# Two attention layers in 128 steps: maximum tiles set ahead of the other lane's scores, dealt by a table, and values of one or two steps at a time

## The chip, the cores and the metric

The kernel runs on all eight cores of one Trainium2 chip. Each core computes one of the batch's eight sequences, and no core waits for another. The metric is the time of one execution in device microseconds of the slowest core.

## What is computed

Two attention layers follow each other on a query x (512 rows of 256) and a context (1024 rows of 256), with 16 heads of 16 columns. The second quantizes its weights to three values.

```python
# layer 0, for one batch
Q, K, V = x @ Wq.T + bq, ctx @ Wk.T + bk, ctx @ Wv.T + bv      # 16 heads of 16
attn = softmax(Q @ K.T / 4)                                     # 512 x 1024 per head
x1 = layernorm((attn @ V) @ W_o.T + b_o + x) * gamma + beta
# layer 1
xn = layernorm(x1) * g + b
q, k, v = xn @ quant(Wq).T + bq, ctx @ quant(Wk).T + bk, ctx @ quant(Wv).T + bv
out = x1 + (softmax(q @ k.T / 4) @ v) @ quant(Wo).T + bo
# quant(W): clip(round(W / mean|W|), -1, 1) * mean|W|
```

## The kernel before

The work is cut into 128 steps. A step is one block of 128 keys for one group of four heads and half of the queries (256). Eight steps make a group G (all 1024 keys); four groups make a unit (all heads); the four units are layer 0 with its two query halves and layer 1 with its two.

A step s has three parts on TensorE. `scores(s)` multiplies a block of keys with the queries of four heads: two heads lie in the upper 64 rows of the operands and two in the lower 64 (the lanes i), so there are four matmuls of 64 rows and 256 columns, in the order head pair j, then lane i. ScalarE turns the result into `probs` with one exponential. `values(s)` multiplies them with the values, four heads beside each other in column groups of 32, into `po`; in the trace each of these four matmuls stands as two records.

The softmax needs each query's maximum before its scores. So for each group there are 16 maximum tiles `("max", G, j, qb, kh, i)`: one matmul of 64 rows and 512 columns into one of three banks of `ring`, which VectorE reduces to one number per row (L978). They run one to two groups ahead of the scores that use them. When 16 are there, VectorE joins them (L962, L963, L966), TensorE transposes them (`maxT`, L634), ScalarE copies them (L862) and a DMA on SP's queue puts them into spare rows of `q_stack`, so that the scores come out with the maximum subtracted.

The other work of TensorE goes through the same three banks: projections of keys, queries and values (`k`, `q1`, `v`), the output projection (`o`), the transposed x (`xnT`), a bias (`bo`) and the mean of the weights (`gam`). A matmul into a bank waits until the item three places ahead in the ring has been emptied by VectorE or ScalarE.

Nothing schedules this at run time. `plan_items()` writes out one list `PLAN[s]` per step from tables of numbers: `TILES_OF` says how many maximum tiles a step gets, `K1_STEPS`, `V1_STEPS` and others in which step other items stand. TensorE then takes `AHEAD[s]` items of the list before the scores and some, up to `BEFORE_VALUES[s]`, before the values, and the rest behind. All engines follow the same list in order. Before, a pair of steps reads: two tiles, scores of s, scores of s+1, two tiles, values of s-2 and s-1 (joint values). `place_max` and `place_attn` on SP's queue are issued in a fixed step of each group, after that step's waits.

## Time and profile before

| | |
|---|---|
| median of three runs | 277.84 us (276.55 to 279.98) |
| profiled execution | 278.42 us, its span 276.6 us |
| spans of the cores | 271.6 to 276.6 us |
| TensorE, VectorE, ScalarE busy in the span | 87%, 75%, 60% |

The span goes from the first to the last instruction of the slowest core, core 4; the 1.8 us between it and the time lie around the program. The engines overlap, so their shares don't add up. Step 0's exponential starts at 42.4 us of the span and step 127's at 265.3.

### The profile page before, as it was taken

To read this page: it belongs to the slowest core of one execution; us is meant where nothing else is said; L and a number is where in the kernel's file an instruction comes from. 1 tells how busy PE (TensorE), PEld (TensorE's weight loads), DVE (VectorE), ACT (ScalarE), POOL (GpSimd) and SP (SyncE) were. 2 spreads that over 40 slices of the span, in tenths; PEclk is the share of its full clock that TensorE was granted. 3 is DMA by queue.
4 is the path that set the end of the run, shared out by engine and by line. 5 is a ranking of instruction groups with operands and counts; after the bars stand their busy time and mean duration, and the time that the engine had idled before them with its cause. 6 is when DMAs were issued, how large, how long until landed. Compare 5 with 4: busy or idle time off the path is not lost.

```text
span 276.6 us, 6802 instructions; the slowest of 8 cores (271.6 to 276.6 us)
## 1 busy us (share of the span) xinstructions
PE 240.4 (87%) x2082; PEld 142.0 (51%) x2082; DVE 207.5 (75%) x384; ACT 166.6 (60%) x217; POOL 80.5 (29%) x83
## 2 busy tenths in 40 slices
PE   7789789799979997979898898888889998999883
PEld 7545566455454553534584554544544554645441
DVE  6767847667769889897839789897877889786034
ACT  3434228656766674575875675566664767577950
POOL 8362890236583494052011000042122000100100
PEclk9899979779999999997999999998988999999995
DMA  6682369000754710000030000000130000010101
GB/s 181 209 226 61 65 193 200 4 2 11 168 151 100 152 32 13 2 12 5 11 117 23 20 4 20 2 11 8 39 104 5 14 11 18 7 49 14 39 2 39
DMA packets 11113, 16.21 MB, mean 59 GB/s; under 512 B 4280, under 2 KB 7608, under 8 KB 11080
## 3 DMA queue, kind: packets, MB, share of 16 engines
q1 hardware_dynamic: 10012, 13.09, 19.3%
q0 software_dynamic: 624, 1.64, 1.8%
q10 hardware_dynamic: 444, 1.06, 1.1%
q8 instruction: 19, 0.31, 0.5%
q14 instruction: 14, 0.11, 0.1%
HBM read 4.79 MB, written 0.52 MB: 19 GB/s over the span
## 4 chain that ended last, share of the span: by engine, by line
PE 55%; DVE 18%; issue 14%; ACT 5%; DMA 5%; POOL 1%; DVEq 1%; ACTq 0%; POOLq 0%; SPq 0%
PE ring L626 18%; PE po L753 15%; DVE negmax L978 13%; PE ps L730 6%; PE ps L578 5%; PE ring L586 4%; PE ring L598 3%; DMA late<-w_qkv 3%; PE ring L634 1%; ACT probs L919 1%; DMA q_stack<-q_split 1%; DVE stats L943 1%; ACT full L822 1%; PE ps L658 1%; DVE nm L962 1%
## 5 line engine op out<-in xcount | busy, mean ns | idle before, releaser
L978 DVE TENSOR_REDUCE negmax<-ring 128x1 f32<-128x512 f32 x256 | 160.7, 683 | 34.6 <-PE ring L626 34.2
L919 ACT ACTIVATE probs<-ps 128x1024 f32<-128x1024 f32 x128 | 125.1, 1022 | 48.0 <-PE ps L730 47.9
L626 PE MATMUL ring<-k_stack,q_stack 64*128 64x512 f32 x256 | 90.9, 483 | 20.2 <-DVE negmax L978 15.1
L626 PEld LDWEIGHTS ring<-k_stack,q_stack 64*128 64x128 f32 x256 | 38.4, 191 | 62.7 <-issue 61.2
L753 PE MATMUL po<-probs,vx 128*32 128x256 f32 x768 | 53.8, 400 | 0.0
L730 PE MATMUL ps<-q_stack,k_stack 64*128 64x256 f32 x512 | 49.3, 296 | 2.4 <-ACT probs L919 1.7
L730 PEld LDWEIGHTS ps<-q_stack,k_stack 64*128 64x128 f32 x512 | 42.6, 195 | 9.4 <-issue 7.0
L753 PEld LDWEIGHTS po<-probs,vx 128*32 128x32 f32 x768 | 20.7, 112 | 20.7 <-issue 12.8
L1229 POOL TENSOR_TENSOR attn<-attn,dens 128x256 f32<-128x256 f32 x5 | 3.6, 727 | 72.1 <-DMA dens<-dinv 72.1
L753 PE MATMUL po<-probs,k_split 128*32 128x256 f32 x256 | 18.0, 401 | 0.0
L1174 POOL TENSOR_TENSOR rstd<-var,mhalf 128x2 f32<-128x2 f32 x4 | 2.9, 714 | 46.6 <-DVE var L948 46.6
L862 ACT CAST nm_t<-ring 8x256 fp32r<-8x256 f32 x16 | 5.7, 358 | 15.0 <-PE ring L634 15.0
L1020 DVE RECIPROCAL dens<-dens 128x64 f32<-128x64 f32 (+1 forms) x12 | 6.0, 523 | 8.3 <-DMA dens<-o_raw 8.3
L962 DVE TENSOR_TENSOR nm<-negmax 128x8 f32<-128x8 f32 x16 | 7.9, 492 | 4.3 <-DVE negmax L978 4.1
L598 PE MATMUL ring<-wo,attn 128*128 128x256 f32 x32 | 9.5, 433 | 1.3 <-DVE attn L1039 1.2
L885 ACT COPY o_raw<-po 128x256 f32<-128x256 f32 x16 | 6.0, 373 | 7.2 <-PE po L753 6.8
L753 PEld LDWEIGHTS po<-probs,k_split 128*32 128x32 f32 x256 | 6.9, 112 | 6.6 <-issue 3.4
L598 PEld LDWEIGHTS ring<-wo,attn 128*128 128x128 f32 x32 | 6.0, 205 | 4.5 <-issue 4.0
L822 ACT ACTIVATE full<-ring,cols,gam 128x512 f32<-128x512 f32 (+1 forms) x8 | 5.1, 668 | 5.2 <-PE ring L586 3.9
L634 PE MATMUL ring<-cols,nm_parts 128*8 128x128 f32 x32 | 6.7, 296 | 1.7 <-DVE negmax L978 1.4
L446 POOL DMA_DIRECT2D q_stack<-q_split x6 | 3.3, 555 | 15.9 <-DVE q_split L423 15.9
L603 PE MATMUL ring<-ones 128*128 128x128 f32 x44 | 6.6, 324 | 1.5 <-DVE ones L1067 1.5
(119 smaller groups left out, 217.0 us busy)
## 6 DMA issues: line engine op xcount, KB each, us to landing
k_stack<-k_split SPq DMA_DIRECT2D x12, 256.0 KB, 3.7
k_stack<-k_split_next SPq DMA_DIRECT2D x9, 256.0 KB, 4.4
q_stack<-q_split SPq DMA_DIRECT2D x9, 128.0 KB, 2.6
attn<-o_raw SPq DMA_DIRECT2D x15, 64.0 KB, 2.0
q_stack<-q_split_next POOLq DMA_DIRECT2D x3, 256.0 KB, 5.6
q_stack<-q_split POOLq DMA_DIRECT2D x6, 128.0 KB, 2.6
dens<-dinv SPq DMA_DIRECT2D x20, 32.0 KB
probs<-ctxT SPq DMA_DIRECT2D x1, 512.0 KB, 4.0
```

The source lines that it names most:

```text
L578: mm = nc.tensor.matmul(dst, a, b, start=(n + c == 0), stop=(n + c == len(pairs) + NC - 2))
L586: mm = nc.tensor.matmul(dst, a, b, start=(c + part == 0), stop=(c + part == NC))
L598: return nc.tensor.matmul(dst[:, 0:D], attn[:, c, P * qb:P * qb + P], wo[:, u // 2, c, :], start=(c == 0), stop=(c == NC - 1))
L603: nc.tensor.matmul(dst[:, 0:P], ones[:], ones[:], start=True, stop=True)
L626: mm = nc.tensor.matmul(dst, q_stack[lane, 2 * g + j, at:at + P], k_stack[l][lane, 2 * g + j, BANK * kh:BANK * kh + BANK], start=True, sto ...
L634: mm = nc.tensor.transpose(dst[0:2 * GH, P * qb:P * qb + P], nm_parts[:, G % 2, qb].rearrange("p k h -> p (k h)").bitcast(F32), eye)
L730: mm = nc.tensor.matmul(ps[:, s % 2, i, HQ * j:HQ * j + HQ], k_stack[l][lane, 2 * g + j, P * kb:P * kb + P], q_stack[lane, 2 * g + j, HQ * ...
L753: mm = nc.tensor.matmul(po[HROWS * h:HROWS * h + VCOLS, :], v[:, h, :], probs[:, s % PROBS, HQ * h:HQ * h + HQ], start=(kb == 0), stop=(kb ...
L822: op = nc.scalar.activation(full_of(item)[:, cs], src[:, cs], ACT.Identity, bias=bias_qk[:, l, m, c:c + 1], scale=gam[:, m:m + 1] if l == ...
L919: nc.scalar.activation(probs[:, s % PROBS, :], ps[:, s % 2].rearrange("p i n -> p (i n)"), ACT.Exp, scale=SCALE).then_inc(probs_ready, 1)
L962: nc.vector.tensor_tensor(whole, first, second, ALU.min).then_inc(max_joined, 1)
L978: nc.vector.tensor_reduce(negmax[:, G % 2, kh, col:col + 1], src, AX.X, ALU.max, negate=True).then_inc(vector_emptied, 1)
```

## The change

Three things change in the code. In `scores` the four matmuls are ordered by lane instead of by head pair, and up to two items of the plan are handed in: each stands ahead of the two matmuls of the lane that a maximum tile doesn't use. `VALUES_AFTER` is read from a table `VALUES_TAKEN` that says for each step how many steps' values it computes, none, one or two. And all tables of the order have new numbers: tiles per step from zero to four, other items in other steps, 9 warming matmuls for 22, three single ones elsewhere.

```diff
-WARMING = 22
+WARMING = 9
-V0_STEP = 2
+V0_STEP = 5
-AHEAD = "20" * 64
+AHEAD = '22221242222212222222422222221222222222212222122222221222222212222222122222221422222212222221122222221222342212222222101223221222'
+VALUES_TAKEN = '00020202020202020211111111111111110202020202020202020202020202020202020202021111111111111111111111111111111102020202020202020202'
-TILES_OF = ("22222222222222222222222222222222",
+TILES_OF = ("30222223303223112424022223131232",
...
-K1_STEPS = (10, 11, 17, 18)
-V1_STEPS = (51, 51, 51, 53)
-QUANT_STEPS = (5, 13, 21, 29)
-RES_STEP = 18
+K1_STEPS = (10, 13, 16, 21)
+V1_STEPS = (51, 51, 51, 51)
+QUANT_STEPS = (4, 10, 23, 25)
+RES_STEP = 6
...
-PLACE_ATTN = 2
-PLACE_MAX = 2
+PLACE_ATTN = 1
+PLACE_MAX = 6
...
-VALUES_AFTER = {s: ([s - 3, s - 2] if s % 2 == 1 else []) if PAIRED else [s - 2] for s in range(2, STEPS)}
+VALUES_AFTER = {s: range(sum(map(int, VALUES_TAKEN[:s])), sum(map(int, VALUES_TAKEN[:s + 1]))) for s in range(STEPS)}
...
-            def scores(s):
+            def scores(s, items):
...
-                for j in range(2):
-                    for i in range(LANES):
-                        lane = slice(LROWS * i, LROWS * i + LROWS)
+                last = 1 - items[0][5] if items and items[0][0] in ("max", "dif") else 0
+                for n, i in enumerate((last, 1 - last)):
+                    for item in items[n:n + 1]:
+                        fill(item)
...
+                    lane = slice(LROWS * i, LROWS * i + LROWS)
+                    for j in range(2):
                         mm = nc.tensor.matmul(ps[:, s % 2, i, HQ * j:HQ * j + HQ],
...
-                for item in items[:ahead]:
+                for item in items[:max(ahead - 2, 0)]:
                     fill(item)
-                scores(s)
+                scores(s, items[max(ahead - 2, 0):ahead])
```

TensorE in steps 94 and 95 before (L626 are maximum tiles, L730 scores, L753 values):

```order
L626 MATMUL ring<-k_stack,q_stack 128x512 x2
L730 MATMUL ps<-q_stack,k_stack 128x256 x8
L626 MATMUL ring<-k_stack,q_stack 128x512 x2
L753 MATMUL po<-probs,k_split 32x256 x8
```

TensorE in the same two steps after (L627 tiles, L734 scores, L757 values):

```order
L627 MATMUL ring<-k_stack,q_stack 128x512
L734 MATMUL ps<-q_stack,k_stack 128x256 x2
L627 MATMUL ring<-k_stack,q_stack 128x512
L734 MATMUL ps<-q_stack,k_stack 128x256 x2
L757 MATMUL po<-probs,k_split 32x256 x4
L627 MATMUL ring<-k_stack,q_stack 128x512
L734 MATMUL ps<-q_stack,k_stack 128x256 x2
L627 MATMUL ring<-k_stack,q_stack 128x512
L734 MATMUL ps<-q_stack,k_stack 128x256 x2
L757 MATMUL po<-probs,k_split 32x256 x4
```

Each tile now stands ahead of two scores, and the eight value matmuls of two steps are four behind each step.

TensorE around steps 49 to 54 before (L586 are layer 1's projections, first of queries, then of values; L634 transposes the maxima):

```order
L586 MATMUL ring<-x_hl,w_hl 128x256 x8
L626 MATMUL ring<-k_stack,q_stack 128x512 x2
L730 MATMUL ps<-q_stack,k_stack 128x256 x8
L626 MATMUL ring<-k_stack,q_stack 128x512 x2
L753 MATMUL po<-probs,vx 32x256 x8
L586 MATMUL ring<-w_hl,ctx_hl 128x256 x24
L730 MATMUL ps<-q_stack,k_stack 128x256 x8
L634 MATMUL ring<-cols,nm_parts 8x128 x2
L586 MATMUL ring<-w_hl,ctx_hl 128x256 x8
L753 MATMUL po<-probs,vx 32x256 x8
L626 MATMUL ring<-k_stack,q_stack 128x512 x2
```

TensorE from step 51's values on after:

```order
L757 MATMUL po<-probs,vx 32x256 x8
L587 MATMUL ring<-w_hl,ctx_hl 128x256 x32
L627 MATMUL ring<-k_stack,q_stack 128x512 x2
L734 MATMUL ps<-q_stack,k_stack 128x256 x4
L627 MATMUL ring<-k_stack,q_stack 128x512
L635 MATMUL ring<-cols,nm_parts 8x128 x2
L627 MATMUL ring<-k_stack,q_stack 128x512
L734 MATMUL ps<-q_stack,k_stack 128x256 x2
L627 MATMUL ring<-k_stack,q_stack 128x512
L734 MATMUL ps<-q_stack,k_stack 128x256 x2
L757 MATMUL po<-probs,vx 32x256 x8
```

All four value projections now stand in one row, and steps 52 and 53, which had no maximum tile, have them.

SP's queue of DMAs after the first loads, before (L461 places maxima, L497 and L503 a group's output, L485 copies keys of layer 1, L534 loads the residual):

```order
L461 DMA q_stack<-nm_t 4x2x256
L497 DMA dinv<-o_raw 16x1x64
L503 DMA attn<-o_raw 64x256
L461 DMA q_stack<-nm_t 4x2x256
L485 DMA k_stack<-k_split_next 32x2x1024 x6
L534 DMA res<-x 128x4x256
```

The same place after (one line number higher):

```order
L462 DMA q_stack<-nm_t 4x2x256
L535 DMA res<-x 128x4x256
L498 DMA dinv<-o_raw 16x1x64
L504 DMA attn<-o_raw 64x256
L462 DMA q_stack<-nm_t 4x2x256
L498 DMA dinv<-o_raw 16x1x64
L504 DMA attn<-o_raw 64x256
L486 DMA k_stack<-k_split_next 32x2x1024 x3
L462 DMA q_stack<-nm_t 4x2x256
L486 DMA k_stack<-k_split_next 32x2x1024 x3
```

The residual's load moves from behind the key copies to behind the first placing of maxima.

## Rows read from the trace of the kernel before

**Rows 1.** The page's first section, busy time of each engine

```profile
PE 240.4 (87%) x2082; PEld 142.0 (51%) x2082; DVE 207.5 (75%) x384; ACT 166.6 (60%) x217; POOL 80.5 (29%) x83
```

**Rows 2.** Waits of the whole span (who <- for whom: us, times, longest)

```profile
DVE negmax L978 <- PE ring L626: 34.2, 42, 4.1
...
PE ring L626 <- DVE negmax L978: 15.1, 41, 1.3
...
PE ps L730 <- ACT probs L919: 1.7, 4, 0.6
```

**Rows 3.** In order of time, steps 112 to 114 (start, length, engine, line)

```profile
246.95 0.50 PE L626 MATMUL ring<-k_stack,q_stack 64*128 64x512 f32 x2
247.06 0.66 PEld L730 LDWEIGHTS ps<-q_stack,k_stack 64*128 64x128 f32 x8
247.29 0.64 PE L730 MATMUL ps<-q_stack,k_stack 64*128 64x256 f32 x8
247.56 2.48 DVE L978 TENSOR_REDUCE negmax<-ring 128x1 f32<-128x512 f32 x4 [0.35 <-PE ring L626]
...
247.77 0.39 PE L626 MATMUL ring<-k_stack,q_stack 64*128 64x512 f32 x1
...
248.39 0.47 PE L626 MATMUL ring<-k_stack,q_stack 64*128 64x512 f32 x1 [0.23 <-DVE negmax L978]
...
248.79 1.07 PE L753 MATMUL po<-probs,vx 128*32 128x256 f32 x16
...
249.79 0.50 PE L626 MATMUL ring<-k_stack,q_stack 64*128 64x512 f32 x2
...
250.40 2.48 DVE L978 TENSOR_REDUCE negmax<-ring 128x1 f32<-128x512 f32 x4 [0.36 <-PE ring L626]
```

**Rows 4.** In order of time, steps without maximum tiles

```profile
260.13 4.04 ACT L919 ACTIVATE probs<-ps 128x1024 f32<-128x1024 f32 x4
...
260.58 1.07 PE L753 MATMUL po<-probs,k_split 128*32 128x256 f32 x16
...
262.69 1.07 PE L753 MATMUL po<-probs,k_split 128*32 128x256 f32 x16
```

**Rows 5.** Stretches: length, busy us (x) of PE, PEld, DVE, ACT, POOL; clock

```profile
41.50:58.60 17.10, 15.28 (x121) 9.44 (x122) 11.60 (x24) 11.17 (x18) 4.41 (x3) 0.82 0.38 84
72.00:87.90 15.90, 13.75 (x131) 8.01 (x127) 11.44 (x22) 10.04 (x12) 9.42 (x8) 1.00 0.59 140
99.70:115.10 15.40, 13.05 (x124) 7.35 (x121) 13.71 (x27) 8.49 (x11) 6.66 (x6) 1.00 0.03 10
131.80:149.00 17.20, 16.11 (x149) 11.06 (x149) 11.52 (x23) 12.46 (x22) 1.66 (x3) 1.00 0.19 59
162.30:176.70 14.40, 13.07 (x125) 7.51 (x122) 13.06 (x28) 8.46 (x10) 0.00 (x0) 1.00 0.03 11
193.20:209.60 16.40, 14.23 (x121) 8.23 (x121) 11.89 (x24) 9.34 (x13) 4.12 (x6) 0.90 0.20 62
```

**Rows 6.** In order of time, two groups of maxima that waited

```profile
131.33 1.29 DVE L978 TENSOR_REDUCE negmax<-ring 128x1 f32<-128x512 f32 x2 [1.60 <-PE ring L626]
...
144.64 3.68 DVE L978 TENSOR_REDUCE negmax<-ring 128x1 f32<-128x512 f32 x6 [4.11 <-PE ring L626]
```

**Rows 7.** Groups of instructions by line, busy us and mean ns of one

```profile
L753 PE MATMUL po<-probs,vx 128*32 128x256 f32 x768 | 53.8, 400 | 0.0
...
L730 PEld LDWEIGHTS ps<-q_stack,k_stack 64*128 64x128 f32 x512 | 42.6, 195 | 9.4 <-issue 7.0
```

**Rows 8.** In order of time, values at the lower clock

```profile
123.98 1.92 PE L753 MATMUL po<-probs,vx 128*32 128x256 f32 x16
```

**Rows 9.** Span and mean granted clock of two cores

```profile
core 3: 271.6 us, clock 0.987
core 4: 276.6 us, clock 0.946
```

**Rows 10.** In order of time, the start of TensorE's work

```profile
1.47 6.64 PE L603 MATMUL ring<-ones 128*128 128x128 f32 x44 [1.47 <-DVE ones L1067]
```

More of the change, by code:

```diff
@@ L93 @@
+V1_STEPS = (51, 51, 51, 51)
+QUANT_STEPS = (4, 10, 23, 25)
+BO_STEPS = (17, 85)
+RES_STEP = 6
+ADD_STEPS = (31, 32, 87, 91)
 COMPACT = ((0, 0), (1, 0), (2, 0), (2, 1), (3, 0))
[L94 to L96 removed]
+COMPACT_INVERT, COMPACT_SPREAD, COMPACT_DIVIDE = (5, 7, 12)
+INVERT_AFTER = {(0, 1): (3, 4, 5, 6), (1, 1): (4, 5, 5, 6), (3, 1): (-8, -7, -5, -5)}
@@ L186 @@
 BY_VECTOR = {item: n for n, item in enumerate([x for x in ORDER if x[0] in BY_VECTOR_KINDS])}
-VALUES_AFTER = {s: ([s - 3, s - 2] if s % 2 == 1 else []) if PAIRED else [s - 2] for s in range(2, STEPS)}
+VALUES_AFTER = {s: range(sum(map(int, VALUES_TAKEN[:s])), sum(map(int, VALUES_TAKEN[:s + 1]))) for s in range(STEPS)}
+assert len(VALUES_TAKEN) == STEPS
+for s in range(STEPS):
+    assert s + 2 - PROBS <= VALUES_AFTER[s].stop <= s
 NORM_STEP = {KB * NG * (u + 1): u for u in range(2)}
@@ L711, in fill @@
                 mm.then_inc(ring_full, 1)
[L713 removed]
+            def scores(s, items):
                 G, kb = s // KB, s % KB
                 g, l, half = G % NG, G // (2 * NG), unit_of(G) % 2
[L716 to L729 removed]
+                last = 1 - items[0][5] if items and items[0][0] in ("max", "dif") else 0
+                for n, i in enumerate((last, 1 - last)):
+                    for item in items[n:n + 1]:
+                        fill(item)
+                    if n == 0 and s < 2:
+                        for m in range(len(START_ITEMS) - START_BANKS, len(START_ITEMS)):
+                            if m % START_BANKS // 2 == s:
+                                wait_emptied(pe, START_ITEMS[m])
+                    elif n == 0:
+                        pe.wait_ge(probs_ready, s - 1)
+                    if n == 0 and kb == 0:
+                        keep_busy(ps[:, s % 2, 0, :], BUSY_PLACED[G])
+                        pe.wait_ge(max_placed[G % 2], (G // 2 + 1) * 16)
+                    lane = slice(LROWS * i, LROWS * i + LROWS)
+                    for j in range(2):
                         mm = nc.tensor.matmul(ps[:, s % 2, i, HQ * j:HQ * j + HQ],
@@ L765, in _ @@
                 first = max(ahead, int(BEFORE_VALUES[s]))
-                for item in items[:ahead]:
+                for item in items[:max(ahead - 2, 0)]:
                     fill(item)
-                scores(s)
+                scores(s, items[max(ahead - 2, 0):ahead])
                 for item in items[ahead:first]:
                     fill(item)
-                for of in VALUES_AFTER.get(s, []):
+                for of in VALUES_AFTER[s]:
                     values(of)
@@ L780, in _ @@
                     project_out(bank, item, c)
-            values(STEPS - 2)
-            values(STEPS - 1)
+            for of in range(VALUES_AFTER[STEPS - 1].stop, STEPS):
+                values(of)
             fill(("dens",))
```

41 lines of the change are left out of this document (14 added, 27 removed).

## The prediction

> **What bounds the kernel now.** I read the page's busy line first, then the waits, then one quiet stretch in order of time, then stretches of the span. The busy line says TensorE 87% and VectorE 75% [rows 1], so neither is full and the question is who waits for whom. The waits answer with a loop: VectorE's tile maxima waited 34.2 us for TensorE's maximum tiles, and the same matmuls waited 15.1 us for VectorE to empty a bank [rows 2].
>
> The quiet stretch shows that loop [rows 3]. Two steps are a pair: four maximum tiles, two scores, two values. The fourth tile starts at 248.39 when VectorE has emptied the first bank; the values follow at 248.79 (0.40 us later) and hold TensorE until 249.79 (1.00 us); the next tile then starts, and VectorE takes it up at 250.40 (0.61 us). VectorE began the previous four at 247.56, so a pair lasts 2.84 us. Of these it works 2.48 us on four tiles (0.62 each) and is idle 0.36. With only three banks its store is empty before the values end. So a quiet pair is neither TensorE's nor VectorE's own work but the path tile, values, tile, maximum.
>
> Without maximum tiles the values start 2.1 us apart (260.58, 262.69) and ScalarE's exponentials run without a break [rows 4]. Over stretches [rows 5], two kinds stand out. Steps 32 to 39 (99.70 to 115.10) and 64 to 71 (162.30 to 176.70) are VectorE's: busy 13.71 of 15.40 and 13.06 of 14.40 us. Steps 0 to 7, 16 to 23, 48 to 55 and 80 to 87 hold projections; there TensorE is idle 1.82, 2.15, 1.09 and 2.17 us, and VectorE starves: 1.60 and 4.11 us before two groups of maxima [rows 6].
>
> **Part 1, maximum tile beside the other half's scores.** Before, tiles stand in pairs of both row halves and so do the scores; both already overlap two and two. The eight scores of a pair of steps take 0.64 us from first start to last end, and the next tile starts 0.48 us after the first of them, 0.12 per two [rows 3]. A pair of tiles is followed by the scores after 0.34 us (246.95 to 247.29). After, four slots of one 512-column tile beside two 256-column scores take about 0.24 each (twice 0.12), 0.96 with all; before, the two pairs' slots are 0.34 and 0.48 and two tiles after the scores some 0.22. That is 1.04 against about 1.06 with its lead-in of 0.10: the reordering alone is worth nothing in TensorE time. Nor does it shorten the quiet loop where two steps' values stay together: the fourth tile still waits for the first bank, its scores (0.24) run beside it, and the values follow 0.40 to 0.45 later. I take 0; the bounds are -0.1 us per pair (a lone tile gets a companion) and +0.45 (first rival). A step with no tile ahead now issues the two scores of one half behind each other: three slots of 0.12 for two, +0.1 us a pair over the six tileless pairs of steps 116 to 127, **+0.6 us**, if ScalarE's run [rows 4] doesn't cover it.
>
> Here the Trainium skill speaks against the change. The trace first: eight score matmuls, four on each half, with loads of their own, end 0.64 us after their start, and their eight loads take 0.66 us, of 195 ns each in the mean [rows 3, 7]. The Trainium skill, TensorE: Matmul & The Clock Gate, section The mechanism, says that a weight load overlaps matmuls in flight only if it is for another row group. By that, each second score of a half would wait, which is the mild form of the first rival; the row speaks against it, since four loads and four matmuls of each half fit in 0.87 us (247.06 to 247.93), less than four times 0.195 and 0.12 behind each other.
>
> **Part 2, values of one step at a time.** Steps 18 to 33 and 76 to 107, 24 pairs, now issue the values of one step in each step. Sixteen value matmul records take 1.00 us to the next tile, and the first starts 0.40 after the tile before it [rows 3]. They run four abreast: 1.07 us for sixteen of 400 ns [rows 7] makes (1.07 - 0.40)/3 = 0.22 per four. One step's values are eight records, two such fours less, and hold 1.00 - 0.44 = 0.56 us. TensorE's step is then 0.10 lead, two slots of 0.24, 0.11 to leave the tiles, and 0.56: 1.25 us, or 2.50 a pair. VectorE needs 2.48, and its three tiles (1.8 us of work) now cover 0.40 + 0.56 + 0.61 = 1.57 us. Its idle 0.36 disappears. I take 2.55 against 2.84, 0.29 a pair. About 18 of the 24 pairs are quiet as in [rows 3]; the others have projections or no tiles: 18 x 0.29 = **-5.2 us**. The bounds are 24 x 0.36 = -8.6 and 0 (second rival: the extra entering and leaving eats it all).
>
> **Part 3, long projections no longer behind values, tiles between.** A key projection stood behind the two steps' values of steps 11 and 17; now only that of step 13 does, with a tile between, though the last value projection of layer zero moves behind those of step 5. The fourth value projection of layer one joins the other three at step 51, with a tile behind it and tiles in steps 52 and 53, where none were. What can be had is at most TensorE's idle time there, 1.82 + 2.15 + 1.09 + 2.17 = 7.2 us [rows 5]; projections themselves remain, and VectorE's 4.11 us of starving stay, as 32 matmuls in a row still stand there. I take a third, **-2.4 us**, bounds 0 and -5.
>
> **Part 4, uneven tiles.** Counted from the table, steps 32 to 39 get 14 tiles for 16 and steps 64 to 71 get 13: five tiles less where VectorE is the bound, 5 x 0.62 = 3.1 us. They come back in steps 48 to 63 (four more), where it starves, but also in steps 96 to 103 (19 for 16), where it is full. Half stays: **-1.5 us**, bounds +1 and -3.
>
> **Part 5, the clock.** At the lower level the same values take 1.92 instead of 1.07 us (123.98) [rows 8]. The cores differ in just this: core 3 at a mean clock of 0.987 needs 271.6 us, core 4 at 0.946 needs 276.6 [rows 9]. If less waiting keeps the clock up, some of these 5 us go; with no row that says how many, I take a third: **-1.5**, bounds +1.7 (one more fall, twice the 0.85 us of these values) and -5.
>
> **Small edits.** 13 fewer warming matmuls: 22 ran from 1.47 for 6.64 us, nearly up to the first projection [rows 10]; I take 0, and if the clock falls by then, up to +1.7, the price just bounded. Three single warming matmuls of 0.15 us (6.64 over 44) lie in waits. On SP the load of the residual moves from step 18 to 6 and waits there for the second quantized weight, with the placing of group 0's outputs, of group 2's maxima and the key copies queued behind; that weight is made by step 12, and the maxima are wanted at step 16, so nothing. Were it later than step 13, the scores of step 16 would wait its whole delay. Placing of maxima is queued earlier in each group and holds up output placings of other groups by no more than their own lead. 0.
>
> **Sum.** +0.6 - 5.2 - 2.4 - 1.5 - 1.5 = -10.0 us. The profiled execution has a span of 276.6 and a time of 278.4; the forecast for such a one is 268.4. It stood 0.6 above the median of the three runs, 277.84, so I give **268.0 us**, 3.5% less.
>
> **The rivals.** First, **slower**: the lone half. A slot of a long tile beside two short scores doesn't overlap as equal pairs do; tile and scores run one after the other, 0.22 + 0.24 for 0.24, +0.22 a slot. The quiet pairs with joint values grow by the slot behind the fourth tile, 0.24, and their TensorE time passes 2.84; the 24 split pairs take 2.50 + 0.88 = 3.4. Of the 58 pairs with tiles the 34 joint ones lose 0.3 each, 10 us, the split ones 3.4 - 2.84 each, 13 us; with these for part 2's gain it gives 268.0 + 5.2 + 23 = 296. If only the second score's load waits (0.1 a slot), it is 34 x 0.1 + 24 x 0.07 = 5.1 for them: 268.0 + 5.2 + 5.1 = 278, no change. From 0.1 us per slot on the change gains nothing. For it speaks that no row shows unequal lengths side by side; against it that the two halves already run beside each other in [rows 3]. 0.08.
>
> Second, **the split values give nothing** (a pair stays near 2.8): 268.0 + 5.2 = 273.2. For it: TensorE's 2.50 and VectorE's 2.48 are so near that every disturbance counts. 0.20.
>
> Third, **the scores come late**: standing behind two waiting tiles, they reach ScalarE in a lump, and what the loop saves turns into waits of the scores for the exponentials (now 1.7 us in all [rows 2]) or of the values: about 277. ScalarE works 60% of the span [rows 1], which speaks against. 0.10.
>
> Fourth, **everything better placed**: part 2 whole (-8.6), part 3 and the clock at -4 each, -1.5, +0.6: 278.4 - 17.5 - 0.4 = 260.5. 0.17. The forecast, 264 to 271.5: 0.45.
>
> **How the numbers follow.** 2% of 277.84 is 5.6 us, about what a measurement of this kernel can tell from no change, so faster is below 272.3. Forecast and fourth rival give 0.62, and half of the second rival (its own spread is 270 to 276) 0.10: 0.72. Within 2%: the rest of the second, the third and the mild form of the first, 0.20. Slower: 0.08. The range runs from 260 to 276.
>
> **What would show it.** Right: in steps 96 to 107 pairs of 2.5 to 2.6 us and no idle VectorE before tiles; in steps 56 to 63 and 110 to 113 pairs of four tiles still near 2.84; one step's values 0.56 us long; steps 32 to 39 under 14 us; fewer falls of the clock. Wrong: a tile and its two scores apart by 0.4 us or more; TensorE waiting for ScalarE by several us; quiet joint pairs of four tiles clearly below 2.84, which would make part 1 worth something I deny it.

## The result and the profile after

The changed kernel takes 271.0 us (median of 4 runs, 269.8 to 272.1), the kernel before 278.1 us beside it (4 runs, 276.6 to 280.0). The ratio is 0.9725, 95% interval 0.9686 to 0.9764: faster by 7.1 us between the medians, by 2.7% in the ratio. In some executions of any of these kernels the cores of one die run at a clearly lower clock and take some per cent longer, and ratios and intervals leave those out. The forecast was 268.0 us in a range of 260 to 276. The profiled execution took 270.7 us, with a span of 268.9 us on its slowest core.

TensorE is now busy 88% of the span and VectorE 75%, about as before. The waits of the changed kernel, core 0, to be laid beside [rows 2]:

```profile
DVE negmax L982 <- PE ring L627: 29.0, 47, 3.5
...
PE ring L627 <- DVE negmax L982: 9.3, 20, 0.9
...
PE ps L734 <- ACT probs L923: 1.7, 5, 0.6
```

VectorE waits 29.0 us for tiles instead of 34.2, and a tile waits 9.3 us for an empty bank instead of 15.1. Of the loop's two sides both gave something; scores wait for ScalarE 1.7 us, as before.

The same steps as in [rows 5], in the same order (steps 0 to 7, 16 to 23, 32 to 39, 48 to 55, 64 to 71, 80 to 87), then steps 96 to 103; columns are the stretch, its length, the busy time and count of PE, PEld, DVE, ACT and POOL, the granted clock, and DMA:

```profile
41.40:56.20 14.80, 12.68 (x118) 8.69 (x119) 11.16 (x24) 11.20 (x19) 9.71 (x4) 1.00 0.66 165
70.10:85.70 15.60, 14.64 (x133) 8.35 (x135) 12.33 (x24) 10.17 (x12) 5.03 (x6) 1.00 0.34 73
98.00:111.10 13.10, 12.49 (x121) 7.77 (x113) 11.96 (x26) 8.63 (x11) 4.75 (x5) 1.00 0.20 47
126.30:147.00 20.70, 18.13 (x159) 12.44 (x157) 13.73 (x26) 13.14 (x21) 1.66 (x3) 0.92 0.16 49
159.90:173.60 13.70, 12.29 (x124) 7.72 (x121) 12.40 (x27) 8.82 (x10) 0.00 (x0) 1.00 0.04 11
188.70:202.90 14.20, 13.70 (x130) 8.08 (x126) 11.26 (x23) 9.57 (x14) 4.17 (x5) 1.00 0.19 63
214.40:226.80 12.40, 11.74 (x121) 6.41 (x115) 11.52 (x22) 8.73 (x11) 0.00 (x0) 1.00 0.05 14
```

Steps 32 to 39 fell from 15.4 to 13.1 us, both at a full clock. Steps 80 to 87 fell from 16.4 to 14.2 and TensorE's idle time there from 2.17 to 0.50 us, and steps 0 to 7 from 17.1 to 14.8, but in these two the core read before had a fallen clock (0.90 and 0.82 in [rows 5]); the shortest that any core takes went from 14.9 to 14.2 and from 15.2 to 14.2. Steps 48 to 55 grew from 17.2 to 20.7: they hold 17 tiles for 14, the four value projections stand in a row (the 4.33 us below), and on this core the clock fell there (0.92). The shortest of any core is 19.2.

```profile
132.61 4.33 PE L587 MATMUL ring<-w_hl,ctx_hl 128*128 128x256 f32 x32
```

```profile
138.44 3.42 DVE L982 TENSOR_REDUCE negmax<-ring 128x1 f32<-128x512 f32 x5 [3.50 <-PE ring L627]
```

The second row answers to the 4.11 us of [rows 6]: VectorE still starves 3.50 us behind that block.

A quiet stretch of single-step values, in order of time, core 0 (steps 26 and 27), to be laid beside [rows 3]:

```profile
89.06 0.49 PE L627 MATMUL ring<-k_stack,q_stack 64*128 64x512 f32 x1
89.06 0.61 PE L734 MATMUL ps<-q_stack,k_stack 64*128 64x256 f32 x3
...
89.40 0.39 PE L627 MATMUL ring<-k_stack,q_stack 64*128 64x512 f32 x1
...
89.72 0.64 PE L757 MATMUL po<-probs,vx 128*32 128x256 f32 x8
90.28 0.68 PE L627 MATMUL ring<-k_stack,q_stack 64*128 64x512 f32 x2
```

A tile and the first score of the other half start together (89.06), the second tile follows 0.34 later, the values stand 0.66 us after the first tile and hold TensorE 0.56 us (89.72 to 90.28). The step is 1.22 us; the prediction had 1.25, and 0.56 for the values. It is a single free step: ScalarE's exponentials of steps 26 and 27 start 1.66 us apart (88.32 and 89.98), since the values before it had waited 0.31 us for a copy. Two such steps in a row stand further down, with the even tiles.

**A measure without the clock's falls.** To compare many kernels I take for each group of eight steps, from the first exponential of one group to that of the next, the shortest time that any of the eight cores needs for it in the profiled execution, and add the groups. A fall of the clock seldom meets the same group on all eight cores, so this "undisturbed" sum leaves the falls out; the median core's own time for the 128 steps, less this sum, is what the falls and their like cost. All in us:

| | undisturbed steps | added on the median core | first exponential at |
|---|---|---|---|
| before | 219.7 | 2.8 | 42.2 |
| changed | 214.2 | 2.2 | 39.7 |

By this measure, from one execution of each, the steps gave 5.5 us, the clock 0.6, the start 2.5 and the end 0.5. The split is rough, and medians of parts don't add up to the whole. A second count uses all executions behind the ratios, 288 cores of before and 32 of changed. The time that a core stands at the lower clock, which is half the upper, is (1 - mean clock) x 2 x span; a line fitted through span against this time gives 270.8 us for a core of before without low clock and 265.1 changed. That is 5.7 less, with the start in it, so the steps then gave some 4 to 5 us. The median core had 12.6 us of low clock before and 9.1 changed, which at the line's 0.2 us for each is 0.7. So in the undisturbed steps, by which I compare the kernels below, a difference of under 1 us says little.

The median core's span fell by more than the time did, from 276.0 to 265.6 us, but five cores of before stood near 276, while changed the slowest (core 0, 268.9) is 3.3 above the median: the time goes by the slowest.

### The profile page after: what moved, and what is told of

It is laid out like the page before. It is cut to its first block, busy times and chain, and to the rows that moved or that the text cites. A ratio compares the mean times of both kernels' runs of the same rounds, so it can differ in the third digit from the quotient of the medians.

```text
span 268.9 us, 6774 instructions; the slowest of 8 cores (264.8 to 268.9 us)
## 1 busy us (share of the span) xinstructions
PE 235.7 (88%) x2068; PEld 143.5 (53%) x2068; DVE 203.0 (75%) x384; ACT 168.8 (63%) x217; POOL 80.7 (30%) x83
## 4 chain that ended last, share of the span: by engine, by line
PE 61%; DVE 11%; issue 10%; DMA 9%; ACT 6%; POOL 1%; ACTq 0%; DVEq 0%; POOLq 0%; SPq 0%
PE ring L627 20%; PE po L757 18%; PE ps L734 8%; DVE negmax L982 8%; PE ps L579 4%; DMA late<-w_qkv 3%; PE ring L599 3%; DMA q_stack<-q_split_next 3%; ACT probs L923 3%; PE ring L587 3%; DMA q_stack<-q_split 1%; ACT full L826 1%; PE ring L635 1%; DMA dens<-o_raw 1%; PE ps L659 1%
## 5 line engine op out<-in xcount | busy, mean ns | idle before, releaser
L982 DVE TENSOR_REDUCE negmax<-ring 128x1 f32<-128x512 f32 x256 | 162.0, 683 | 29.9 <-PE ring L627 29.0
L923 ACT ACTIVATE probs<-ps 128x1024 f32<-128x1024 f32 x128 | 128.4, 1023 | 49.9 <-PE ps L734 48.8
L627 PE MATMUL ring<-k_stack,q_stack 64*128 64x512 f32 x256 | 94.6, 463 | 15.0 <-DVE negmax L982 9.3
L734 PE MATMUL ps<-q_stack,k_stack 64*128 64x256 f32 x512 | 87.4, 310 | 2.5 <-ACT probs L923 1.7
L627 PEld LDWEIGHTS ring<-k_stack,q_stack 64*128 64x128 f32 x256 | 42.4, 185 | 60.1 <-issue 57.6
L734 PEld LDWEIGHTS ps<-q_stack,k_stack 64*128 64x128 f32 x512 | 60.3, 186 | 9.8 <-issue 8.4
L757 PE MATMUL po<-probs,vx 128*32 128x256 f32 x768 | 55.6, 392 | 1.2 <-ACT o_raw L889 1.2
L757 PEld LDWEIGHTS po<-probs,vx 128*32 128x32 f32 x768 | 18.7, 109 | 16.3 <-issue 3.5
L757 PE MATMUL po<-probs,k_split 128*32 128x256 f32 x256 | 18.8, 388 | 0.0
L579 PE MATMUL ps<-ctx_hl,w_hl 128*128 128x512 f32 x24 | 8.9, 520 | 2.7 <-ACT ctx_hl L894 2.7
L424 POOL CAST k_split<-full 128x512 fp32r<-128x512 f32 x4 | 2.4, 612 | 22.4 <-ACT full L826 22.4
L757 PEld LDWEIGHTS po<-probs,k_split 128*32 128x32 f32 x256 | 5.9, 108 | 4.9 <-issue 0.6
L579 PEld LDWEIGHTS ps<-ctx_hl,w_hl 128*128 128x128 f32 x24 | 5.9, 255 | 4.8 <-issue 3.6
```

The costliest lines, as they stand in the source:

```text
L579: mm = nc.tensor.matmul(dst, a, b, start=(n + c == 0), stop=(n + c == len(pairs) + NC - 2))
L627: mm = nc.tensor.matmul(dst, q_stack[lane, 2 * g + j, at:at + P], k_stack[l][lane, 2 * g + j, BANK * kh:BANK * kh + BANK], start=True, sto ...
L734: mm = nc.tensor.matmul(ps[:, s % 2, i, HQ * j:HQ * j + HQ], k_stack[l][lane, 2 * g + j, P * kb:P * kb + P], q_stack[lane, 2 * g + j, HQ * ...
L757: mm = nc.tensor.matmul(po[HROWS * h:HROWS * h + VCOLS, :], v[:, h, :], probs[:, s % PROBS, HQ * h:HQ * h + HQ], start=(kb == 0), stop=(kb ...
L923: nc.scalar.activation(probs[:, s % PROBS, :], ps[:, s % 2].rearrange("p i n -> p (i n)"), ACT.Exp, scale=SCALE).then_inc(probs_ready, 1)
L982: nc.vector.tensor_reduce(negmax[:, G % 2, kh, col:col + 1], src, AX.X, ALU.max, negate=True).then_inc(vector_emptied, 1)
```

## The experiments

Each kernel has two parts of code (the interleaving and the single-step values) and tables (the deal of tiles, and the places of all other work). The first two runs take one part of code back.

```
-VALUES_TAKEN = '000202...020211111111...1102...0202'
+VALUES_TAKEN = '000202...02020202020202...0202...0202'
```

> The changed kernel with the values of two steps together everywhere, as before (tiles, items, interleaving and warming as changed). Theory A, that single-step values in 24 pairs are the largest part of the gain (5.2 us in the prediction): about 276 us, 5 over the changed kernel, with TensorE's maximum tiles waiting for VectorE again well above the 9.3 us they waited in the changed kernel, steps 96 to 103 at 13.5 us (19 tiles of 0.71) instead of 12.3. Theory B, that the extra entering and leaving eats it: within 1.5 us of the changed kernel.

Measured: 275.6 us, ratio to before 0.9935 (0.9894 to 0.9976), undisturbed 218.2 us. Taking the single-step values back costs 4.6 us of the time (5.8 by the ratios), 4.0 of the undisturbed steps. It falls mostly in the second row of steps that have them: steps 80 to 87 take 15.3 for 14.2, 88 to 95 12.4 for 11.6, 104 to 111 14.7 for 13.8; nothing moves in steps 40 to 71. In the first row only 0.2 us comes (steps 24 to 31), and steps 96 to 103 take 12.6 us, not the 13.5 expected. The waits show the loop of the old pairs come back:

```profile
DVE negmax L982 <- PE ring L627: 36.4, 52, 3.3
...
PE ring L627 <- DVE negmax L982: 16.7, 34, 0.9
```

The second run records both tiles ahead of all four scores, in the old order of the scores. It isn't the old text, which had two tiles ahead of the scores in even steps and two behind them in odd ones; here they stand ahead in every step:

```
-for n, i in enumerate((last, 1 - last)):
-    for item in items[n:n + 1]: fill(item)
-    ...two scores of half i
+for item in items: fill(item)
+...four scores, j outer, i inner
```

> The changed kernel with both tiles ahead of all four scores, and the scores in the old order (head pair, then lane); all tables as changed. Theory A, that a tile beside the other lane's scores is worth nothing by itself: within 1.5 us of the changed kernel, 271. Theory B, that it hides the tiles' waits behind scores: 3 to 6 us slower than the changed kernel, with longer waits of the tiles for VectorE. Below 269 if unequal lengths side by side cost something.

Measured: 275.0 us, ratio 0.9874 (0.983 to 0.9918), undisturbed 217.8. So on these tables the interleaving is worth 3.6 to 4 us, where the prediction had nothing. The tiles' waits for VectorE hardly grew (10.6 us for 9.3), against theory B; it is VectorE that waits longer for tiles, 36.1 us for 29.0. The exponentials show where, one row a step; steps 88 to 92 of this kernel, core 2:

```profile
204.23 1.02 ACT L922 ACTIVATE probs<-ps 128x1024 f32<-128x1024 f32 x1 [0.21 <-PE ps L733]
205.64 1.02 ACT L922 ACTIVATE probs<-ps 128x1024 f32<-128x1024 f32 x1 [0.38 <-PE ps L733]
207.48 1.03 ACT L922 ACTIVATE probs<-ps 128x1024 f32<-128x1024 f32 x1 [0.56 <-PE ps L733]
208.71 1.02 ACT L922 ACTIVATE probs<-ps 128x1024 f32<-128x1024 f32 x1 [0.20 <-PE ps L733]
210.38 1.03 ACT L922 ACTIVATE probs<-ps 128x1024 f32<-128x1024 f32 x1 [0.65 <-PE ps L733]
```

and the same steps changed, core 4:

```profile
199.17 1.02 ACT L923 ACTIVATE probs<-ps 128x1024 f32<-128x1024 f32 x1 [0.24 <-PE ps L734]
200.41 1.02 ACT L923 ACTIVATE probs<-ps 128x1024 f32<-128x1024 f32 x1 [0.21 <-PE ps L734]
202.17 1.03 ACT L923 ACTIVATE probs<-ps 128x1024 f32<-128x1024 f32 x1 [0.47 <-PE ps L734]
203.40 1.02 ACT L923 ACTIVATE probs<-ps 128x1024 f32<-128x1024 f32 x1 [0.20 <-PE ps L734]
205.02 1.02 ACT L923 ACTIVATE probs<-ps 128x1024 f32<-128x1024 f32 x1 [0.60 <-PE ps L734]
```

The steps are 1.41, 1.84, 1.23 and 1.67 us against 1.24, 1.76, 1.23 and 1.62, 0.30 us over four. The third, 1.23 in both, has one tile ahead and one behind in either kernel and compares nothing. TensorE's rows of the first show what the order does. Both tiles ahead, core 2:

```profile
203.34 0.50 PE L627 MATMUL ring<-k_stack,q_stack 64*128 64x512 f32 x2
...
204.58 0.67 PE L627 MATMUL ring<-k_stack,q_stack 64*128 64x512 f32 x2
...
205.41 0.64 PE L756 MATMUL po<-probs,k_split 128*32 128x256 f32 x8
```

and changed, core 4:

```profile
199.48 0.49 PE L627 MATMUL ring<-k_stack,q_stack 64*128 64x512 f32 x1
...
199.82 0.39 PE L627 MATMUL ring<-k_stack,q_stack 64*128 64x512 f32 x1
...
200.15 0.64 PE L757 MATMUL po<-probs,k_split 128*32 128x256 f32 x8
```

A step in which nothing waits (203.34 to 204.58) is 1.24 us with both tiles ahead, and the changed kernel's free steps are 1.23 to 1.24, so in TensorE's own time the interleaving is indeed worth nothing. But in the next step the bank of the second tile isn't empty yet. With both tiles ahead it starts 0.20 us after the first (0.67 for the two, 0.50 where free), all scores stand behind it, and the values start 0.83 us after the first tile. Interleaved, the second tile stands 0.34 us behind the first in any case, the wait vanishes in that, and the values start after 0.67. Over the pair of steps 23 and 24, with two tiles each, that is 2.67 us with both tiles ahead and 2.50 interleaved, and 2.64 and 2.50 over steps 88 and 89 (medians of the cores, between exponentials). Of the 3.6 us, 2.1 lie in the steps with single values.

Then the other side, each part of code put into the kernel before. The interleaving alone, with all tables of before and the values two and two:

```
-AHEAD = "20" * 64
+AHEAD = "22" * 64          # and scores(s, items) as changed
```

> The kernel before with the new order of scores alone: two tiles in every step, each ahead of the other lane's two scores, values of two steps together in odd steps, all other tables as before. Theory A, that the quiet loop of 2.84 us a pair stays because the fourth tile still gates the values: 277 to 279, no change. Theory B, that tiles beside scores shorten it: 272 to 275. If unequal lengths don't overlap: above 283.

Measured: 283.9 us, ratio 1.016 (1.009 to 1.024), undisturbed 220.7. The time is above what either theory had, and above 283, but not because unequal lengths don't overlap: the quiet pair is 2.87 us (its rows stand in the part on the prediction). The undisturbed steps lose 1.0 us, steps 48 to 55 alone 1.1, and what the falls of the clock add to the median core grew from 2.8 to 5.4 us. The single-step values alone, from step 18 to the end:

```
-VALUES_AFTER = {s: ([s - 3, s - 2] if s % 2 == 1 else []) ...}
+VALUES_AFTER: one step's values in each step from 18 to 127
```

> The kernel before with values of one step in each step from step 18 on, tables and scores as before (tiles stand together, ahead of the scores in even steps and behind them in odd ones). Theory A, that splitting the values alone breaks the loop: quiet pairs of about 2.6 us, 268 to 272 in all. Theory B, that without tiles beside scores TensorE is the bound (0.34 or 0.24 for tiles, 0.24 for scores, 0.56 for values, twice): pairs of 2.7 to 2.8, 274 to 278.

Measured: 284.8 us, ratio 1.022 (1.014 to 1.030), undisturbed 221.0, again slower than either theory. TensorE in order of time, steps 96 to 98, core 2:

```profile
221.49 0.50 PE L731 MATMUL ps<-q_stack,k_stack 64*128 64x256 f32 x4
221.83 0.39 PE L627 MATMUL ring<-k_stack,q_stack 64*128 64x512 f32 x2
...
222.72 0.92 PE L627 MATMUL ring<-k_stack,q_stack 64*128 64x512 f32 x2
...
224.37 0.50 PE L731 MATMUL ps<-q_stack,k_stack 64*128 64x256 f32 x4
224.71 0.39 PE L627 MATMUL ring<-k_stack,q_stack 64*128 64x512 f32 x2
```

and VectorE:

```profile
222.32 2.48 DVE L979 TENSOR_REDUCE negmax<-ring 128x1 f32<-128x512 f32 x4 [0.42 <-PE ring L627]
225.20 1.29 DVE L979 TENSOR_REDUCE negmax<-ring 128x1 f32<-128x512 f32 x2 [0.39 <-PE ring L627]
```

The old order has the tiles behind the scores in one step and ahead of them in the next. With values in every step, pairs of tiles start 0.89 and then 1.99 us apart (221.83, 222.72, 224.71), VectorE runs dry in the long gap and waits 0.39 to 0.42 us, as it did 0.36 before [rows 3], and the pair is 2.88 us (221.49 to 224.37), not 2.5. Single values need tiles at even distances, which two tiles ahead in every step give. The interleaving itself isn't needed for that: the free step of the second experiment, with both tiles ahead of all four scores, is 1.24 us, though the step behind it waits.

Both parts of code with the tables of before:

```
-AHEAD = "20" * 64
+AHEAD = "22" * 64          # scores and VALUES_TAKEN as in the two above
```

> The kernel before with both: each tile ahead of the other lane's scores, two tiles a step, and values of one step in each step from 18 on; the other tables as before. Theory A, that the two together break the loop and the uneven tables add only 3 to 4 us: 270 to 273, quiet pairs at 2.5 to 2.6 us. Theory B, that most of the change's gain is in the tables: 275 to 278.

Measured: 279.4 us, ratio 1.003 (0.997 to 1.009), undisturbed 219.1. Together they undo each other's harm and no more. Yet the quiet pairs are as theory A had them. Between the starts of the exponentials of a regular group, in us (median of the cores; the head of a column is the pair's first step):

| | 96 | 98 | 100 | 102 |
|---|---|---|---|---|
| before | 2.84 | 2.84 | 3.37 | 2.72 |
| interleaving alone | 2.88 | 2.87 | 3.25 | 2.87 |
| single values alone | 2.88 | 2.88 | 3.62 | 2.92 |
| both | 2.47 | 3.04 | 3.54 | 2.51 |

With both, the two quiet pairs get shorter by 0.37 and 0.21 us, but the pair in which the last group's output is copied out and the one in which maxima are joined get longer by 0.20 and 0.17. So breaking the loop leaves a gain of 0.2 us in four pairs. And the tables without either:

```
 TILES_OF, steps of the other work: as changed
 VALUES_TAKEN and the scores: as in the first two experiments
```

> The changed kernel with its dealt tables, but with both ways of recording TensorE's work taken back: the values of two steps stand together everywhere, and both maximum tiles stand ahead of all four scores. Alone, each taken back cost 0.0210 (single-step values) and 0.0149 (interleaving) of the time before. Theory A, the three parts add up: 0.9725 + 0.0210 + 0.0149 = 1.008 of the time before, near 280.5 us, so the tables alone give nothing. Theory B, the two ways of recording repair the same waits (either of them gets the tile to VectorE in time), so taking back the second hurts more than the first: 1.02 or above, 284 us or more. Rival C, the tables carry the gain by themselves and the parts overlap: 0.99 to 1.00, 275 to 278 us.

Measured: 283.8 us, ratio 1.020 (1.007 to 1.033), undisturbed 223.9. The interval is wide: it holds theory A's 1.008 too, and the three executions that the ratio counts have a median of 282.7 us. The profiled execution took 288.1 us, the slowest of the five, but leaving out its two longest cores doesn't change the undisturbed sum. That sum is 2.1 us above the 221.8 that the two single losses would give (214.2 + 4.0 + 3.6), which speaks for theory B. The eight combinations, undisturbed steps in us:

| | neither | interleaved | single values | both |
|---|---|---|---|---|
| tables of before | 219.7 | 220.7 | 221.0 | 219.1 |
| dealt tables | 223.9 | 218.2 | 217.8 | 214.2 |

No part gives anything alone (+1.0, +1.3, +4.2); on the dealt tables each part of code gives 5.7 to 6.1 us without the other, and 3.6 to 4.0 with it.

Two things differ between the rows besides the tables. With the tables of before, "neither" and "single values" have the tiles ahead of the scores only in even steps, all others have them ahead in every step; so +1.0 and the step from 221.0 to 219.1 hold both the new order of the scores and the new place of the tiles, which no run separates there. And single values run to step 127 in the upper row, but stand only in steps 18 to 33 and 76 to 107 in the lower. That has a price in steps 112 to 127: the upper row takes 17.4 us there with "neither", 17.8 with "single values" and 18.8 with "both", the lower row 17.2 to 17.4 in all four.

Two kernels take the tables apart, with both parts of code. Even tiles, all else as changed:

```
-TILES_OF = ("30222223302223112424022223131232", ...)
+TILES_OF = ("22222222222222222222222222222222", ...)   # as before; AHEAD "22"
```

> The changed kernel with the tiles dealt as before, two to nearly every step and both ahead of the scores; single-step values, the interleaving and the places of all other work as changed. It separates the two halves of the tables. Theory A, the uneven tiles are the part that pays: steps 32 to 39 get 16 tiles again and cost 14.5 us or more (13.0 with 14), and the time goes to 278 us, ratio 1.00, as with all the tables of before. Theory B, the places of the projections and additions pay: steps 96 to 103 (16 tiles for 19) shrink below 12 us, steps 32 to 39 grow by 5 x 0.62 / 2 at most, and the time stays within 272 to 274 us.

Measured: 272.0 us, ratio 0.980 (0.972 to 0.987), undisturbed 216.0: theory B, with 13.9 us for steps 32 to 39 and 11.5 for 96 to 103. This kernel has the quiet pairs that the prediction describes. VectorE works off eight tiles without a break while TensorE's tiles start 1.23 and 1.24 us apart, step by step (core 3, steps 94 to 97):

```profile
213.27 4.99 DVE L982 TENSOR_REDUCE negmax<-ring 128x1 f32<-128x512 f32 x8 [0.26 <-PE ring L627]
...
213.90 0.50 PE L627 MATMUL ring<-k_stack,q_stack 64*128 64x512 f32 x1
...
215.13 0.50 PE L627 MATMUL ring<-k_stack,q_stack 64*128 64x512 f32 x1
...
216.37 0.50 PE L627 MATMUL ring<-k_stack,q_stack 64*128 64x512 f32 x1
```

The complement has the changed deal of tiles and the other work where it was:

```
 TILES_OF, AHEAD, BEFORE_VALUES, VALUES_TAKEN: as changed
-K1_STEPS = (10, 13, 16, 21); V1_STEPS = (51, 51, 51, 51); ...
+K1_STEPS = (10, 11, 17, 18); V1_STEPS = (51, 51, 51, 53); ...   # and BETWEEN, WARMING
```

> The complement of the kernel with even tiles: both ways of recording of the change, its uneven tiles and its single-step values, but the start, the projections, additions, placings and their sides of the tiles where they stood before. With all tables of before it was 279.4 us, with only the tiles even 272.0, changed 271.0. Theory A, the two halves of the tables add up: the uneven tiles are worth 1.0 us here too, 278.4 us, ratio near 1.00. Theory B, the tiles were dealt around the new places and fit only these: 281 us or more, steps 16 to 23 and 48 to 63 longer than in either. Rival C, each half alone reaches most of the gain: 272 to 275 us.

Measured: 281.8 us, ratio 1.013 (1.008 to 1.017), undisturbed 218.2: theory B in the time. Steps 48 to 55 take 22.6 us for 19.2 changed and 16 to 23 take 16.4 for 15.6; steps 56 to 63 stay at 12.9. With both parts of code:

| tables | undisturbed | added on the median core | of its steps at the low clock | time |
|---|---|---|---|---|
| all of before | 219.1 | 5.4 | 18.0 | 279.4 |
| only the tiles changed | 218.2 | 5.5 | 17.9 | 281.8 |
| only the other work changed | 216.0 | 1.3 | 4.3 | 272.0 |
| all changed | 214.2 | 2.2 | 4.3 | 271.0 |

The places of the other work (with the start and the warming) are worth 7.4 us of the time where the tiles are even, 6.5 by the ratios; the uneven tiles 1.0 with them (the intervals overlap) and -2.3 without. The first row has single values to step 127, which makes its steps 112 to 127 0.9 us longer than with only the other work changed, so part of the first row's distance isn't the places. With the changed tiles, where nothing else differs, the places are worth more: 10.8 us of the time, 4.0 of them undisturbed steps. More than half of the 7.4 is the second column, and the third shows that this is the clock: it is (1 - granted clock) x 2 x length over the 128 steps, 18 us with the old places and 4.3 with the new. The kernel before has 17.8 there, but only 2.8 us in the second column: the same falls cost the new code more. The page's row of the granted clock in 40 slices of the span, first with only the tiles changed:

```profile
PEclk9999979759999999995695999999999999999998
```

then with only the other work changed:

```profile
PEclk9595998899999999999999999999999999999997
```

With the old places the clock falls near 35, 52, 127 and 147 us on this core, the last two about the value projections of steps 48 to 55; with the new ones it falls in the first 50 us and then no more. That is one core of each; core 0 of the changed kernel fell in steps 48 to 55 too (0.92 above). The old places with single values alone were the worst (8.1 us added), with two cores of one execution as examples:

```profile
core 2: 276.0 us, clock 0.978
...
core 5: 284.0 us, clock 0.949
```

Two small edits were undone alone, in one line each:

```
-WARMING = 9
+WARMING = 22
```

> The changed kernel with 22 warming matmuls at the start instead of 9. Theory A, that the cut lets the clock stand at its lower level in the first projections on some cores (the slowest cores of the changed kernel had it until 16 to 18 us): the slowest core gains 1 to 3 us, 268 to 270, and step 0's exponential comes earlier on the slowest cores. Theory B, that the late cores are late by the arrival of their first DMAs: no change within 0.7 us.

Measured: 271.8 us, ratio 0.978 (0.971 to 0.985), undisturbed 213.7: no difference.

```
-V1_STEPS = (51, 51, 51, 51)
+V1_STEPS = (51, 51, 51, 53)
```

> The changed kernel with the fourth value projection of layer one back in step 53 instead of 51, its place before. Steps 48 to 55 took 19.3 us or more in the changed kernel against 17.2 before, with three tiles more. Theory A, that the longer row of projections costs about 1 us of ScalarE and VectorE starving: 1 us faster, 270. Theory B, that the place is as good as the other: same within 0.7 us.

Measured: 273.4 us, ratio 0.983 (0.978 to 0.988). Steps 48 to 55 take 20.6 us undisturbed for 19.2. The block of four is the better place, against theory A: behind the second block VectorE waits once more, 2.57 us (core 6).

At last two tries at a better kernel. Single-step values in steps 34 to 75 too:

```
-VALUES_TAKEN = '...11111111111111110202...0202021111...'
+VALUES_TAKEN = '...11111111111111111111...1111111111...'
```

> The changed kernel with the values of one step at a time in all steps from 18 to 107, also in steps 34 to 75, where the change leaves them two and two. If single values shorten a quiet pair by 0.1 to 0.29 us each wherever they stand, the 21 further pairs give 2 to 5 us, mostly in steps 56 to 63 (12.9 us as changed) and 72 to 75: 266 to 269 us. Rival: where steps hold one tile, or three and four, of the uneven deal (steps 40 to 55 above all), entering and leaving the values twice as often costs TensorE more than the loop gives back, since there TensorE is the bound: 272 to 276 us, with steps 40 to 55 longer.

Measured: 271.2 us, ratio 0.976 (0.969 to 0.984), undisturbed 214.2, the same as changed: steps 48 to 55 give 0.9 us, 72 to 79 lose 0.8, steps 56 to 63 stay at 12.9. And even tiles in steps 8 to 23 alone:

```
-TILES_OF = ("30222223302223112424022223131232",
+TILES_OF = ("30222223222222222222222223131232",
```

> The changed kernel, with the tiles of steps 8 to 23 dealt two to a step (32 for 32, so all other groups keep theirs). The kernel with all tiles even took 12.9 us for steps 8 to 15 and 14.9 for 16 to 23, the changed one 14.0 and 15.6. Theory A, what a group takes hangs on its own tiles and work: these 16 steps give back 1.1 + 0.7 = 1.8 us, 269.2 us, ratio 0.966. Theory B, the gain of the even deal there is paid back elsewhere (steps 0 to 7 took 15.8 us with even tiles for 14.3, where the last tiles of the start wait): 271 us, no difference from the changed kernel.

Measured: 269.6 us, ratio 0.970 (0.964 to 0.975), undisturbed 213.8. Steps 16 to 23 give the 0.7 us, steps 8 to 15 nothing (14.0 still), so the 12.9 there seems to hang on the group before, which took 1.0 us longer with even tiles. It is the fastest kernel here, but its interval holds the changed kernel's 0.9725.

## Why the prediction was right, and where it was wrong

- **Sign and size.** Faster by 7.1 us where 10.0 was forecast; the bound it named, the loop of tile, values, tile, maximum, is what moved. But that the sum came near is in part luck: a term that it put at nothing gives 3.6 us, one of 5.2 gives 4.0, one of 1.5 some 0.6, the start was left out, and the parts depend on each other so that no sum of them is the whole. The last sum also subtracts 0.4 where the sentence has 0.6; with that it is 267.8.
- **Part 1, the interleaving, 0 and +0.6 us: the step that failed.** "The reordering alone is worth nothing in TensorE time" is right: a free step takes 1.23 to 1.24 us in either order, and in the kernel with interleaving alone the quiet pair of joint values is 2.87 us against 2.84. From that I concluded that it gives nothing, and on the dealt tables it gives 3.6 us of steps. What I missed is the bank of the second tile. With both tiles ahead of the scores in every step, a wait of the second for its bank, 0.20 us in the rows shown, delays the scores and all that stands behind them; with scores between the tiles it is hidden. I priced the interleaving in the old pair of joint values, and the single step without a wait for a bank. The 2.50 of part 2 holds only with part 1; without it such a pair takes 2.64 to 2.67.

  The +0.6 us for steps without tiles wasn't seen either: steps 120 to 127 take 7.2 us in both kernels, ScalarE covers them as the text allowed, and the values there start 2.1 us apart again (251.05 and 253.12, as in [rows 4]).
- **The lone half, first rival: fell.** In the interleaved pair of joint values just named, the slots of a tile beside two scores are no longer than the prediction had them, 0.24 us and a lead-in of 0.10. Rows of that pair, interleaving alone, core 4:

```profile
248.38 0.49 PE L627 MATMUL ring<-k_stack,q_stack 64*128 64x512 f32 x1
248.38 0.61 PE L734 MATMUL ps<-q_stack,k_stack 64*128 64x256 f32 x3
248.72 0.39 PE L627 MATMUL ring<-k_stack,q_stack 64*128 64x512 f32 x1
248.83 0.28 PE L734 MATMUL ps<-q_stack,k_stack 64*128 64x256 f32 x1
248.95 0.39 PE L627 MATMUL ring<-k_stack,q_stack 64*128 64x512 f32 x1
248.96 0.39 PE L734 MATMUL ps<-q_stack,k_stack 64*128 64x256 f32 x2
248.98 2.48 DVE L982 TENSOR_REDUCE negmax<-ring 128x1 f32<-128x512 f32 x4 [0.39 <-PE ring L627]
...
249.82 0.47 PE L627 MATMUL ring<-k_stack,q_stack 64*128 64x512 f32 x1 [0.47 <-DVE negmax L982]
```

  The tiles stand 0.34 and 0.23 us apart with the scores between them. By the Trainium skill, TensorE: Matmul & The Clock Gate, section The mechanism, a load overlaps matmuls in flight only where the row group differs; at the prediction's estimate of 0.1 us a slot that would be 0.2 in each step. This pair alone can't tell, as the fourth tile waits 0.47 us for VectorE and would hide it; a step in which nothing waits can. It takes 1.24 us with the scores alternating between the halves (second experiment) and 1.23 to 1.24 with two of one half behind each other (changed), so here the measurement decides against that price.
- **Part 2, single-step values, -5.2 us.** The mechanism is right and exact where nothing disturbs it: the step 1.22 to 1.24 us (1.25), the values 0.56 (0.56), and with even tiles the quiet pair 2.47 to 2.51 (2.55) with VectorE's idle time gone. The term is too large: it counts 18 of the 24 pairs as quiet and the others at nothing, but in a regular group only two of four pairs are quiet, and the other two get longer, by 0.20 and 0.17 us. It measured -4.0 to -4.6 us over the 24 pairs, 0.17 to 0.19 each for 0.29 in 18. One cause is a new wait, as here with even tiles, core 3, where a group's values wait for the bank that ScalarE copies out:

```profile
217.60 0.64 PE L757 MATMUL po<-probs,vx 128*32 128x256 f32 x8 [0.50 <-ACT o_raw L889]
```

  This wait was 0 for the values before [rows 7] and is 1.2 us changed. And part 2 has a condition that the prediction doesn't name: where tiles stand ahead of the scores in one step and behind them in the next, single values lose 1.3 us. In the changed kernel itself the sign that the prediction named, pairs of 2.5 to 2.6 us in steps 96 to 107, holds for one pair of six (2.51); the others are 2.73 to 5.17, with none to four tiles to a step.
- **Part 3, placed projections, -2.4 us.** Taken for a third of the idle time. The places are worth 3.1 us of undisturbed steps given both parts of code (219.1 to 216.0), of which 0.9 lies in steps 112 to 127, where the values differ too, and 4.0 with the changed tiles; both are within its bounds. Of the single steps named in it, joining the fourth value projection gives 1.4 us of steps and 2.4 of the time.
- **Part 4, uneven tiles, -1.5 us.** 216.0 to 214.2 undisturbed and 1.0 us of the time, whose intervals overlap. Against even tiles steps 32 to 39 give 0.9 (13.0 us, under 14, as said) and 64 to 71 give 0.7 (13.7); steps 96 to 103 with 19 tiles take 12.3 us, 0.65 a tile, close to VectorE's 0.62, where 16 tiles took 11.7.
- **Part 5, the clock, -1.5 us.** Between the two kernels it measures -0.6 to -0.7. But the kernel with both parts of code and old tables adds 5.4 us on its median core, so the places hold off some 3 to 4 us that the new code would have cost. The price of low clock that [rows 9] give isn't that of the new code: core 4 had (1 - 0.946) x 2 x 276.6 = 29.9 us at the low level and core 3 7.1, and the 22.8 us more cost 5.0, 0.22 us for each. A line fitted through the eight cores' times for the 128 steps gives 0.20 there and 0.24 changed, but 0.38 and 0.34 with both parts of code on the old places (with the old and the changed tiles); the two cores of the single-values kernel shown above differ by 8.0 us for 16.9 us of low clock, 0.47. By the Trainium skill, same page, section Terms, throttled time costs its half. The traces show less in each of these kernels, least before; the rest of that half seems to be hidden behind the work of other engines.
- **Second rival** (split values give nothing, 273.2) fell by the first experiment. The **third** (scores late) didn't come: 1.7 us, as before. The **fourth** needed 8.6, 4 and 4 us of part 2, part 3 and the clock, and they gave 4.0, about 3 and 0.6.
- **Small edits, 0.** Right for the warming. The start, which the sum left out, gave 2.5 us in the one execution seen of each kernel: first exponentials at 40.5 to 42.2 us in the five kernels with the old start, 39.3 to 41.4 in the nine with the new, so perhaps 1 to 2 us. Which of its moves does it wasn't tried.

What stays open: why interleaving alone makes steps 48 to 55 1.1 us longer, which single placing keeps the clock up and why, and on the old tables what the new order of the scores does apart from the new place of the tiles.

## What to carry to other kernels

Price a reordering with its waits in it, and in the steps as the other parts of the change leave them: where a queue's head waits, what stands behind it is the cost, and an order that puts independent work ahead of the waiter pays there alone. Parts of a schedule don't add: here three parts lose 1.0, 1.3 and 4.2 us of steps each and together gain 5.5, so one part tried alone says little, and a table tuned with one order must be tuned again with the other. A saving priced on the regular stretch must be priced at the heads of the groups too: here they gave back two thirds of it. And a move that shortens the loop can lose the gain to the clock, so measure the undisturbed steps and the falls apart.

## What the hardware showed that I had not expected

- A 512-column tile on one half and 256-column scores on the other run side by side from the same moment (89.06 and 89.06), and a second score of the same half costs no visible time: the free step is 1.23 to 1.24 us in either order.
- Time at the low clock doesn't cost the same in every order of the same work: 0.20 us per us in the kernel before, 0.24 in the changed kernel, 0.34 to 0.38 with the new code on the old places, over the steps of eight cores each.
- With the per-step code the same, the places of the other work changed the low clock of the median core's steps from 17.9 to 4.3 us (changed tiles, one execution of each).
